# Layer 3's experts: norms and gates at the slots, results added into the output by accumulating scatters

**Trace summary.** One profiled execution on the slowest core, in us unless ns is written; L12 is line 12 of the kernel. 1 busy time (PEld: TensorE's weight loads), 2 busy tenths in 40 slices (PEclk: granted clock), 3 DMA queues, 4 the chain that ended last, 5 costly groups with the idle time before them and its releaser, 6 DMA issues.

```text
span 1303.9 us, 17599 instructions
## 1 busy us (share of the span) xinstructions
PE 1078.3 (83%) x6301; PEld 650.2 (50%) x6302; DVE 758.0 (58%) x2164; ACT 449.0 (34%) x828; POOL 352.5 (27%) x390
## 2 busy tenths in 40 slices
PE   7889999987689986897988999997898874199970
PEld 5356666654434435334764566665354432166650
DVE  2567777778646666764664445655367755433325
ACT  1445555520034433552223233331344432132210
POOL 0130000011521264201314132000324444446661
PEclk9999999975589986897998999999799886599995
DMA  6090000030000002000003453341000001341117
GB/s 172 24 345 1 1 1 1 1 81 0 0 1 2 1 1 103 1 1 1 1 1 66 92 106 66 67 100 31 1 2 21 21 26 33 98 120 31 32 37 202
DMA packets 51986, 61.65 MB, mean 47 GB/s; under 512 B 6136, under 2 KB 39004, under 8 KB 50946
## 3 DMA queue, kind: packets, MB, share of 16 engines
q1 hardware_dynamic: 47298, 52.17, 15.6%
q0 software_dynamic: 4608, 8.44, 2.0%
HBM read 40.32 MB, written 21.31 MB: 47 GB/s over the span
## 4 chain that ended last, share of the span: by engine, by line
PE 62%; DVE 16%; issue 10%; ACT 4%; another core or an unknown queue 3%; DMA 3%; POOL 2%; DVEq 0%; SPq 0%; POOLq 0%
PE bank L994 8%; PE bank L522 5%; PE bank L1008 5%; PE bank L404 5%; PE bank L447 5%; DVE nmax L1793 4%; PE bank L1056 4%; PE bank L384 2%; PE bank L433 2%; PE bank L440 2%; PE bank L1067 2%; PE bank L576 2%; DVE x L2365 1%; DVE x L1736 1%
## 5 line engine op out<-in xcount | busy, mean ns | idle before, releaser
L994 PE MATMUL bank<-big_b 128*128 128x512 f32 x288 | 140.4, 613 | 0.0
L1793 DVE TENSOR_REDUCE nmax<-bank 128x16 f32<-128x1024 f32 x64 | 78.4, 1224 | 67.3 <-PE bank L527 31.4
L1488 POOL TENSOR_SCALAR xn<-x,mean,rstd 128x128 f32<-128x128 f32 x64 | 50.4, 797 | 218.8 <-PE bank L504 115.7
L1646 POOL DMA_INDIRECT expert_outs<-big_a,big_b x80 | 77.8, 972 | 67.5 <-DVE big_a L2343 45.5
L1396 ACT ACTIVATE att<-bank 128x512 f32<-128x512 f32 (+1 forms) x72 | 42.9, 596 | 141.1 <-PE bank L994 140.6
L2264 DVE TENSOR_TENSOR att<-att,bank 128x512 f32<-128x512 f32 (+1 forms) x72 | 49.2, 684 | 68.7 <-PE bank L1008 64.6
L1008 PEld LDWEIGHTS bank<-big_b,att 128*128 128x128 f32 (+1 forms) x576 | 72.8, 192 | 32.7 <-issue 18.6
L1633 POOL DMA_INDIRECT expert_rows<-big_a,big_b x64 | 63.2, 988 | 79.0 <-ACT big_a L1228 36.3
L1736 DVE SCALAR_TENSOR_TENSOR x<-bank,tg,x 128x128 f32<-128x128 f32 (+3 forms) x80 | 42.9, 537 | 70.6 <-PE bank L447 47.1
L1008 PE MATMUL bank<-big_b,att 128*128 128x128 f32 (+1 forms) x576 | 77.9, 279 | 5.3 <-DVE x L1736 3.5
L1056 PE MATMUL bank<-big_b 128*128 128x512 f32 (+1 forms) x192 | 74.0, 529 | 0.0
(11 more groups left out here) (386 smaller groups left out, 2205.6 us busy)
## 6 DMA issues: line engine op xcount, KB each, us to landing
big_a<-gates SPq DMA_DIRECT2D x14, 1024.0 KB, 9.5
expert_rows<-big_b SPq DMA_DIRECT2D x1, 5160.0 KB, 20.0
expert_outs<-big_b SPq DMA_DIRECT2D x1, 4096.0 KB, 32.0
big_a<-expert_outs SPq DMA_DIRECT2D x8, 512.0 KB, 6.9
big_a<-expert_rows SPq DMA_DIRECT2D x1, 2580.0 KB
x<-in_x SPq DMA_DIRECT2D x1, 2048.0 KB, 8.3
big_a<-in_mask SPq DMA_DIRECT2D x2, 1024.0 KB, 12.9
big_b<-in_w_in SPq DMA_DIRECT2D x1, 2048.0 KB, 7.7
```

The costliest lines, as they stand in the source:

```text
L994: mm = nc.tensor.matmul(bank[2 * (n % 3) + k][:, :], w13[:, k, c * 128:(c + 1) * 128], xnT_all[:, g * GW:(g + 1) * GW], start=True, stop=True)
L1646: nc.gpsimd.indirect_dma_start(outs3, bass.IndirectOffsetOnAxis(numbers3[:, ex, i:i + 1].bitcast(u32), 0), xs[:, ex, i, 0:D], None, bounds ...
L1793: nc.vector.tensor_reduce(nmax[:, j], psum[:, 2048:3072].rearrange("p (h t) -> p h t", t=T), AX.X, MAX, negate=True).then_inc(s.free, 1)
```

**Old kernel.**

| what | us |
|---|---|
| median of 3 runs | 1304.16 (1304.11 to 1306.52) |
| profiled execution: its own time / its span | 1305.88 / 1303.9 |
| busy over the span: PE, DVE, ACT, POOL | 1078.3, 758.0, 449.0, 352.5 |
| L1633 POOL, 64 scatters of rows to the slots | 63.2 busy, mean 0.988 |
| L1646 POOL, 80 scatters of results | 77.8 busy, mean 0.972 |

**Computes.**

```python
def _moe_forward(x, Wg, W_in, W_out):          # E, K, F = 8, 2, 256
    b, t, h = x.shape
    xf = x.reshape(-1, h)                      # 4096 tokens of 128
    S = xf.shape[0]
    C = int(math.ceil(K * S / E * CAP_FACTOR)) # 1280 slots for each expert
    logits = xf @ Wg
    probs = jax.nn.softmax(logits, axis=-1)
    top_vals, top_idx = jax.lax.top_k(probs, K)
...
    keep = loc < C
    gates = top_vals * keep.astype(top_vals.dtype)
    denom = jnp.maximum(gates.sum(-1, keepdims=True), 1e-09)
    gates = gates / denom
...
    buf = jnp.zeros((E, C + 1, h), x.dtype).at[e_flat, l_flat].set(xk)
    inp = buf[:, :C]
    hid = jnp.einsum('ech,ehf->ecf', inp, W_in)
    a, g = jnp.split(hid, 2, axis=-1)
    hid = jax.nn.gelu(a, approximate=False) * g
    out_e = jnp.einsum('ecf,efh->ech', hid, W_out)
...
    gathered = out_pad[e_flat, l_flat].reshape(S, K, h)
    y = (gathered * gates[..., None]).sum(axis=1)
    return y.reshape(b, t, h)
...
x = x + jnp.tanh(g_xattn[3]) * _L3_xattn_ref(_layernorm(x, axis=-1), ctx_1024, ...)
x = x + jnp.tanh(g_ffn[3]) * _L3_ffn_ref(_layernorm(x, axis=-1), L3_ffn_Wg, L3_ffn_W_in, L3_ffn_W_out)
return x
```

**Modification.** The rows that are scattered to the slots are now the raw `x` with 14 further numbers: the token's number, its mean and variance, its two places, its second choice and its eight logits. The roots, norms and gates are computed behind the read of the slots, for each span: VectorE makes roots and gates, ScalarE norms each chunk in place. The evacuation of the second product multiplies by the gate. `x` is stored to the output ahead of the experts, and the scatters of results add into the output in HBM; an expert's scatters wait until those of the expert before have landed. The second table, its read, the adds and the store behind them are gone. The blocks of scatters to the slots that GpSimd interleaves with the attention begin one batch earlier.

```diff
-        x = sb("x", [128, NT, D])
+        ID, MEAN, VAR, PLACES, SECOND, LOGITS = D, D + 1, D + 2, D + 3, D + 5, D + 6
+        W3 = D + 6 + NE3
+        xw = sb("xw", [128, NT, W3])
+        x = xw[:, :, 0:D]
...
-        W3, ST3 = D + 1, CAP3 // 128
+        ST3 = CAP3 // 128
         NOWHERE = 1 << 20
         NB3 = NT // TPG
         rows3 = nc.dram_tensor("expert_rows", (NE3 * CAP3, W3), f32).ap()
-        outs3 = nc.dram_tensor("expert_outs", (TOP3 * B * S, D), f32).ap()
+        out_rows = out.rearrange("p t d -> (t p) d")
         blank = big_b[:, region3:region3 + 8 * W3].rearrange("p (r c) -> p r c", c=W3)
-        xr = scratch(big_a, 8192, 128, NT, W3)
         xs = scratch(big_a, 0, 128, NE3, ST3, W3)
-        yt = scratch(big_a, 0, 128, 4, TOP3, 2 * GW)
...
+            for g in range(NG):
+                sp.wait_ge(narrow.p_read, 2 * g + 2)
+                sp.dma_start(out[:, TPG * g:TPG * g + TPG, :], x[:, TPG * g:TPG * g + TPG, :]).then_inc(dma_out, 16)
...
             sp.wait_ge(dma_slots, RETURNED)
-            for n in range(4):
-                for k in range(TOP3):
-                    rows_n = slice((k * 4 + n) * 2 * GW, (k * 4 + n + 1) * 2 * GW)
-                    sp.dma_start(yt[:, n, k].rearrange("p (j d) -> p j d", d=D),
-                                 outs3[rows_n].rearrange("(j p) d -> p j d", p=128)).then_inc(dma_span[n], 16)
-            for g in range(NG):
-                sp.wait_ge(k3.added, g + 1)
-                sp.dma_start(out[:, TPG * g:TPG * g + TPG, :], x[:, TPG * g:TPG * g + TPG, :]).then_inc(dma_out, 16)
...
                 def features(q):
                     ex, i, n = chunks[q]
-                    for span, (start, end) in enumerate(SPANS):
-                        if (ex, i) == (start, 0):
-                            pe.wait_ge(dma_span[span], 16)
+                    pe.wait_ge(k3.normed, q + 1)
...
-                def expert_rows(i):
-                    act.wait_ge(k3.root, i // 2 + 1 if i < NB3 - 2 else i - 2)
-                    for t in range(TPG * i, TPG * i + TPG):
-                        ins = nc.scalar.activation(xr[:, t, 0:D], x[:, t], ACT.Identity, bias=shift3[:, t:t + 1],
-                                                   scale=root3[:, t:t + 1])
-                    ins.then_inc(front_sems.xn, 1)
-
...
-                widths = [min(TPG, ST3 - i) * 128 for ex in range(NE3) for i in range(0, ST3, TPG)]
+                chunks = [(ex, i, min(TPG, ST3 - i)) for ex in range(NE3) for i in range(0, ST3, TPG)]
+
+                def norms(q):
+                    ex, i, n = chunks[q]
+                    act.wait_ge(k3.root, 1 + sum(ex >= start for start, _ in SPANS[1:]))
+                    for j in range(i, i + n):
+                        ins = nc.scalar.activation(xs[:, ex, j, 0:D], xs[:, ex, j, 0:D], ACT.Identity,
+                                                   bias=shift3[:, ex, j:j + 1], scale=root3[:, ex, j:j + 1])
+                    ins.then_inc(k3.normed, 1)
+
+                def exponentials(span):
+                    start, end = SPANS[span]
+                    act.wait_ge(k3.z, span + 1)
+                    nc.scalar.activation(z3[:, start:end], z3[:, start:end], ACT.Exp).then_inc(k3.exp, 1)
 
                 def features(q):
+                    w = chunks[q][2] * 128
                     act.wait_ge(m.xT, T3 + q + 1)
                     if q > 1:
                         act.wait_ge(e.h, e3["h"] + 2 * q - 2)
-                    nc.scalar.copy(xsT[:, q % 2, 0:widths[q]], bank[0][:, 0:widths[q]]).then_inc(m.xT_evac, 1)
-
+                    nc.scalar.copy(xsT[:, q % 2, 0:w], bank[0][:, 0:w]).then_inc(m.xT_evac, 1)
+
+                norms(0)
+                norms(1)
+                exponentials(0)
                 features(0)
-                for q in range(len(widths)):
-                    if q + 1 < len(widths):
+                for q, (ex, i, n) in enumerate(chunks):
+                    if q == 3:
+                        exponentials(1)
+                        exponentials(2)
+                    if q == 11:
+                        exponentials(3)
+                    if q + 2 < len(chunks):
+                        norms(q + 2)
+                    if q + 1 < len(chunks):
                         features(q + 1)
                     for u in (2 * q, 2 * q + 1):
                         act.wait_ge(e.h, e3["h"] + u + 1)
                         if u > 2:
                             act.wait_ge(e.act, e3["act"] + u - 2)
-                        nc.scalar.activation(ga[:, u % 3, 0:widths[q]], bank[1 + 2 * (u % 3)][:, 0:widths[q]],
+                        nc.scalar.activation(ga[:, u % 3, 0:n * 128], bank[1 + 2 * (u % 3)][:, 0:n * 128],
                                              ACT.Gelu).then_inc(e.nonlinear, 1)
 
...
-                        if b > 8:
-                            to_slots(*divmod(b - 9, 2))
+                        if b > 7:
+                            to_slots(*divmod(b - 8, 2))
 
...
                     pool.wait_ge(k3.slots, i + 1)
-                    pool.wait_ge(front_sems.xn, F3S["xn"] + i + 1)
                     if i == 0:
-                        pool.wait_ge(dma_fill, 32)
+                        pool.wait_ge(dma_fill, 16)
                 elif i:
                     pool.wait_ge(dma_second[(i - 1) % 2], 16 * TPG * ((i - 1) // 2 + 1))
                 k, done = (0, dma_slots) if first else (1, dma_second[i % 2])
                 for t in range(TPG * i, TPG * i + TPG):
                     nc.gpsimd.indirect_dma_start(
-                        rows3, bass.IndirectOffsetOnAxis(slots3[:, k, t:t + 1].bitcast(u32), 0), xr[:, t, :], None,
+                        rows3, bass.IndirectOffsetOnAxis(slots3[:, k, t:t + 1].bitcast(u32), 0), xw[:, t, :], None,
                         bounds_check=NE3 * CAP3 - 1, oob_is_err=False).then_inc(done, 16)
 
             def from_slots():
+
+
                 q = 0
+                pool.wait_ge(dma_out, 16 * NG)
                 for ex in range(NE3):
+                    if ex:
+                        pool.wait_ge(dma_slots, SLOTTED + 16 * ST3 * ex)
                     for i in range(ST3):
                         if i % TPG == 0:
                             q += 1
...
                         if i == 0 and ex in (0, 1, 2, 4):
                             pool.wait_ge(k3.numbered, (0, 1, 2, 4).index(ex) + 1)
                         nc.gpsimd.indirect_dma_start(
-                            outs3, bass.IndirectOffsetOnAxis(numbers3[:, ex, i:i + 1].bitcast(u32), 0), xs[:, ex, i, 0:D], None,
-                            bounds_check=TOP3 * B * S - 1, oob_is_err=False).then_inc(dma_slots, 16)
+                            out_rows, bass.IndirectOffsetOnAxis(numbers3[:, ex, i:i + 1].bitcast(u32), 0), xs[:, ex, i, 0:D], None,
+                            bounds_check=B * S - 1, oob_is_err=False, compute_op=ADD).then_inc(dma_slots, 16)
 
...
+                def moments(b):
+                    for t in (2 * b, 2 * b + 1):
+                        nc.vector.bn_aggr(xw[:, t, MEAN:VAR + 1], stats[:, t])
+
...
                 def mark(i):
                     tiles = slice(TPG * i, TPG * i + TPG)
                     per_expert = [128, TOP3, NE3, TPG]
+                    nc.vector.tensor_copy(xw[:, tiles, SECOND], ix83[:, tiles, 1])
...
+                    tensor_scalar(xw[:, tiles, PLACES:PLACES + TOP3].rearrange("p t k -> p k t"), packed, float(NOWHERE), None, ADD)
...
-                    roots(NT - 8, 4)
+                    moments(B - 2)
...
-                    roots(NT - 4, 4)
+                    moments(B - 1)
...
+            def places3():
+
+                first = rank[:, 64:72]
+                step(stt(limit3, kconst[:, 2, 0:NE3], float(CAP3), first, MUL, ADD))
+                step(tensor_tensor(second, slot_f.unsqueeze(1).broadcast_to([128, NE3, ST3]),
+                                   first.unsqueeze(2).broadcast_to([128, NE3, ST3]), ALU.is_ge))
+
             def experts3():
                 chunks = [(ex, i, min(TPG, ST3 - i)) for ex in range(NE3) for i in range(0, ST3, TPG)]
 
-                def result_rows(n):
-                    start, end = SPANS[n]
+                def roots(n):
+
+                    span = slice(*SPANS[n])
+                    v, r, w = var3[:, span], root3[:, span], tmp3[:, span]
                     dve.wait_ge(dma_span[n], 16)
-                    stt(numbers3[:, start:end], second[:, start:end], float(B * S), xs[:, start:end, :, D],
-                        MUL, ADD).then_inc(k3.numbered, 1)
-
-                def evacuated(q):
+                    step(tensor_scalar(v, xs[:, span, :, VAR], LN_EPS, None, ADD))
+                    step(tensor_scalar(r.bitcast(i32), v.bitcast(i32), -0.5, float(0x5f3759df), MUL, ADD))
+                    for _ in range(3):
+                        step(tensor_tensor(w, r, r, MUL))
+                        step(stt(w, w, -0.5, v, MUL, MUL))
```

(143 more changed lines are left out.)

**Effect.** Run time went up by 1.0%.

The changed kernel takes 1320.38 us (median of 10 runs, 1314.95 to 1325.9) where the kernel before takes 1307.0 us beside it (1304.11 to 1309.77): a ratio of 1.0104, 95% interval 1.0079 to 1.0129. It is slower. The profiled execution after has a span of 1318.4 us, 14.5 us more than before.

A forecast was written before the change was run, and what follows sets the result against it. TensorE was to keep setting the pace at 15.90 us per expert, GpSimd just under it at 15.1. Sum: 1304 - 26.5 + 2 - 4 + 6.5 + 8 + 3 = 1293 us, range 1279 to 1315 us.

The forecast's parts named there:

- The step that failed: GpSimd during the experts: ten scatters at 1.28 us spacing and one 2.3 us landing make 15.1 us, just under an expert's 15.90.
- 3 us in all for the read-modify-write: Scatters of results: 3 us added to the whole kernel's time because accumulating scatters read, add and write.
- The strongest way to a slower kernel: GpSimd between experts: landing waits cost 4 us more per expert, GpSimd becomes the bound, about 1316 us; slower given 0.20.
- The tail: Behind the experts: read back, adds and store, from 1277.3 us to the end, are removed, about 26.5 us less.
- The landing term: After the last scatter: an accumulating one lands perhaps 2 us later than a plain one.
- The front: Ahead of the experts: roots leave VectorE, so GpSimd, idle 7.00 us for late slots, goes on some 4 us earlier.
- The price of the moved work: Roots, norms and gates at the experts: first features about 6.5 us later, plus 8 us for later VectorE blocks.
- 6.5 us at the start: Start of the experts: small VectorE operations, two norm blocks on ScalarE and an exponential with table load delay the first features.
- 8 us in five blocks: During the experts: later roots and gates hold VectorE in five blocks of some 5 us; TensorE's lead covers about half.
- the accumulation's two terms: Scatters of results: 2 us for the last one's later landing and 3 us for the read-modify-write.

**Why the prediction was wrong.**

The kernel was forecast at 1293 us, faster, and took 1320.38 us, slower by 1.04%. **The main cause is the accumulating scatter: it holds GpSimd for 1.545 us where a plain one takes 0.972, and the scatters of one expert must land before those of the next go out.** An expert's ten thus take GpSimd some 20.7 us, and TensorE, which had set the pace at 15.90 us for an expert, runs ahead and is done 47 us before the last scatter goes out. With plain scatters and all else unchanged the kernel took 1289.45 us; the whole rest of the change is worth a gain of about 1.1%, and the accumulation, with the landings that it must wait for, turns it into a loss.

1. *The step that failed: an expert's ten scatters were put at 10 x 1.28 + 2.3 = 15.1 us, under TensorE's 15.90, with 3 us in all for the read-modify-write.* Measured are nine spacings of 1.85 us and one of 3.9 to 4.1 us at the turn, 20.7 us; ten spacings of 1.85 us alone, 18.5 us, are already above TensorE's 15.90. The margin was 0.8 us on ten instructions, 0.08 us each, and no row had ever priced such an instruction. The scatters' stretch grew by 40.6 us; with plain scatters it grew by 11.8 us (1137.54 to 1273.16, against 123.8 us). The kernel before with nothing changed but the accumulation took 1332.67 us, 2.1% more, which shows the price without any of the other parts.

2. *The strongest way to a slower kernel was named rightly and held too unlikely.* As an expert's scatters must land before the next expert's go, 4 us more for each expert were to make GpSimd the bound and give 1316 us; a slower kernel got a chance of 0.20. It was 5.6 us for each expert (20.7 - 15.1). Its parts, taken off one after the other: with the odd experts' results going to a second table, so that no scatter waited for the expert before, the kernel took 1299.54 us, some 18 us less by the ratios to the kernel before (1.0104 and 0.9966) and no longer slower than that; from there to plain scatters it is another 0.7%, some 10 us. In this order the waits cost more than the longer instructions, but only together with them: with plain scatters, waits kept, only one of the seven turns waited for a landing. That the accumulation makes such waits necessary is what the Trainium skill says in "DMA: Bandwidth & Descriptors", section "Rules for kernel authors": an accumulating DMA reads its destination and writes it later, and another write that lands in between is lost, so one waits for the earlier DMA's semaphore. No run here took that ordering away on rows that two experts share; what the runs show is its price, 2.4 to 2.6 us of idle GpSimd at each of seven turns.

3. *The tail was nearly right.* Taking off the read back, the adds and the store, less 2 us for the later landing of an accumulating scatter, was put at 24.5 us and gave 21.7 us: 7.2 us from the last scatter to the end instead of 28.9. The landing term was too large: with accumulation alone put into the kernel before, the read behind the last scatter went out 3.25 us after it instead of 2.26, 1.0 us later. What fills the rest of the 7.2 us shows in no row; with plain scatters it was 8.8 us.

4. *The front gained three times what was forecast, and not by the forecast's path.* The forecast was 4 us, because GpSimd, no longer held by late slots once the roots leave VectorE, would go on earlier behind the attention. The last scatter to the slots went out 12.7 us earlier, but nothing of that lies behind the attention: from its last residual to the last scatter to the slots it is 22.6 us in both traces. The attention itself was shorter. From its first to its last residual it took 163.1 and 161.2 us in the traces of the two kernels with the old front, and 142.7 to 147.4 us in those of the four with the new one. During the attention GpSimd had waited 36.3 us for ScalarE's normed rows; after the change no norm stands there, and GpSimd waits only for VectorE's slots. Which part of the change (the roots off VectorE, the norms off ScalarE, the earlier blocks of scatters) earned the gain was not tried. That it was larger than forecast was luck.

5. *The price of the moved work was put too low.* 6.5 us at the start (its own parts, 2.5, 3.3 and 1.28, add up to 7.1) and 8 us in five blocks were forecast, 14.5 in all. From the last scatter to the slots to the first transposes it took 11.3 us instead of 6.9, 4.4 more. From there to the end of the last product it took 136.0 us instead of 130.2; but this compares accumulating scatters with plain ones, and TensorE's stretch depends on these too. With plain scatters on both sides it is 145.5 against 130.2 us, with accumulating ones 136.0 against 118.1. So the moved work cost about 20 us (4.4 + 15.3) between kernels with plain scatters and 22 us (4.3 + 17.9) between kernels with accumulating ones. In the changed kernel this price did not set the time, as GpSimd ended 47 us behind TensorE. The first exponential needed no table load of its own; later in the trace there were two loads for exponentials and two more for the gelu behind them, 1.28 us each.

Without the accumulation's two terms the forecast sum stands at 1288 us (1304 - 26.5 - 4 + 6.5 + 8), beside the 1289.45 us measured with plain scatters. That they agree is luck. In that kernel's trace (span 1282.0 us, its fastest execution) the last scatter to the slots went out 21.2 us earlier than before, where 4 were forecast; from there to the last scatter of results it took 19.4 us longer, where 14.5 were forecast; and the tail gave 20.0 us, where 26.5 were forecast.

**What to carry to other kernels.**

When a change swaps an instruction for a form that no row prices, and many of them run on an engine that will be within a few per cent of setting the pace, the whole forecast hangs on that one price: measure the form first, in the kernel that exists (here a single word changed 80 scatters and showed the 0.57 us). An ordering wait costs little while its engine has slack (with plain scatters one turn of seven waited for it), and 2.4 to 2.6 us at every turn here once that engine is the bound; two targets in turn took the wait off, but what merging them would cost was not run. A stage that lets its engine run ahead without limit hides a slow consumer until the end: compare the last instruction of the one with that of the other.

**What the runs showed of the hardware.**

- The same indirect scatter of 128 rows of 512 bytes holds GpSimd 0.972 us plain and 1.545 us accumulating, with 32 and 144 packets, and 1.542 us into the second table of the kernel before, so the longer time does not come from the output as its target.
- With 64 rows and 80 packets an accumulating scatter still takes 1.408 us: by these two sizes some 0.27 us of the 1.545 go by the rows, an estimate from a single trace of each.
- From the issue of the last scatter to the first that waited for its landing it is 4.0 us accumulating (1226.55 to 1230.55) and 3.0 us plain (1209.36 to 1212.38). Accumulating scatters that follow at 1.85 us keep that spacing with more of them in flight.
- TensorE's stretch over the eight experts, from the first transposes to the end of the last product, was shorter where the scatters accumulate: 118.1 against 130.2 us in the kernel before, 136.0 against 145.5 us in the changed kernel. In the two traces with plain scatters ScalarE and VectorE are idle at times for a releaser that the profile does not name, in those with accumulating ones they are not. No run shows why.
